# One head per contraction tile, with the causal mask and the negated maxima as rows of the query and key tiles

**Trace summary.** The page is one execution under the profiler, slowest core; times in us unless marked ns, Lnnn a source line. Parts: engine busy times, 40 slices in busy tenths (PEclk is TensorE's granted clock), DMA queues, the critical chain, the costliest instruction groups (busy, mean ns, idle before and its releaser), DMA issues.

```text
span 2762.2 us, 68104 instructions
## 1 busy us (share of the span) xinstructions
PE 2363.5 (86%) x22960; PEld 1762.1 (64%) x22960; DVE 1983.9 (72%) x3969; ACT 1664.1 (60%) x4088; POOL 1214.5 (44%) x1469
## 2 busy tenths in 40 slices
PE   3698999988899998899999888999886666579999
PEld 1566667766666776666667666666655444456688
DVE  3777776777777777777777777777776667557763
ACT  1566766657676666666666566666555556576610
POOL 4454444435444544544454444444443445752000
PEclk8899999999999999999999999999998888889999
DMA  6332332233233223323332232233123223433300
GB/s 148 76 68 61 73 55 47 47 64 82 50 76 61 50 47 63 82 48 65 65 58 47 62 56 48 61 67 61 36 48 65 55 54 77 73 120 124 107 9 24
DMA packets 171532, 178.04 MB, mean 64 GB/s; under 512 B 37136, under 2 KB 145552, under 8 KB 171152
## 3 DMA queue, kind: packets, MB, share of 16 engines
q1 hardware_dynamic: 167056, 164.77, 28.1%
q0 software_dynamic: 4096, 8.53, 1.1%
HBM read 125.01 MB, written 48.23 MB: 63 GB/s over the span
## 4 chain that ended last, share of the span: by engine, by line
PE 62%; DVE 16%; issue 11%; ACT 5%; DMA 3%; POOL 2%; DVEq 1%; SPq 1%; ACTq 0%; POOLq 0%
PE ps_c L840 14%; PE ps_c L849 12%; PE ps_a L765 4%; PE ps_c L929 4%; DVE a_x L954 3%; PE ps_a L746 3%; PE ps_st L849 3%; PE ps_s L703 3%; PE ps_s L706 3%; PE ps_st L717 3%; PE ps_st L718 3%; DVE negm L1032 3%; PE ps_c L787 2%; PE ps_a L757 2%; DVE c_x L954 1%
## 5 line engine op out<-in xcount | busy, mean ns | idle before, releaser
L529 POOL TENSOR_TENSOR pr_lo<-pr 128x512 f16<-128x512 f32 x640 | 695.0, 1086 | 1124.5 <-ACT pr L626 1051.7
L597 ACT ACTIVATE shift<-mask_ts,negm 128x128 bf16<-128x128 bf16 x2560 | 811.7, 390 | 199.5 <-DVE negm L1032 199.0
L1032 DVE TENSOR_REDUCE negm<-ps_s 128x4 f32<-128x512 f32 x640 | 436.8, 683 | 267.9 <-PE ps_s L706 267.1
L626 ACT ACTIVATE pr<-ps_st 128x512 f32<-128x512 f32 x640 | 371.4, 580 | 107.7 <-PE ps_st L718 107.6
L717 PE MATMUL ps_st<-ident,shift 128*128 128x128 bf16 x2560 | 375.5, 227 | 45.8 <-ACT shift L597 45.7
L840 PE MATMUL ps_c<-c_xt,w1s 128*128 128x512 f16 x1728 | 401.1, 383 | 9.6 <-DVE act L1122 4.8
L718 PE MATMUL ps_st<-qs,ks 128*128 128x128 f16 x2560 | 375.4, 226 | 4.1 <-issue 4.1
L849 PE MATMUL ps_c<-w2s,hid 128*128 128x256 f16 x3072 | 356.1, 272 | 0.2
L717 PEld LDWEIGHTS ps_st<-ident,shift 128*128 128x128 bf16 x2560 | 259.9, 102 | 91.6 <-ACT shift L597 52.5
L703 PE MATMUL ps_s<-mask_ts,ident 128*128 128x512 bf16 x640 | 257.4, 402 | 64.7 <-DMA ks<-stack_d 49.0
L849 PEld LDWEIGHTS ps_c<-w2s,hid 128*128 128x128 f16 x3072 | 290.7, 98 | 33.8
(11 more groups left out here) (127 smaller groups left out, 3865.1 us busy)
## 6 DMA issues: line engine op xcount, KB each, us to landing
stack_d<-qk_hl SPq DMA_DIRECT2D x80, 512.0 KB, 2.8
qs<-stack_d SPq DMA_DIRECT2D x160, 256.0 KB, 5.0
ks<-stack_d SPq DMA_DIRECT2D x320, 128.0 KB, 5.0
raw_f<-in_L_tok_w_dram SPq DMA_DIRECT2D x8, 1024.0 KB, 6.0
raw_f<-in_L_ffn_W_dram SPq DMA_DIRECT2D x8, 1024.0 KB, 5.3
pr<-in_L_ffn_W_dram SPq DMA_DIRECT2D x7, 1024.0 KB, 6.1
out_dram<-x SPq DMA_DIRECT2D x8, 512.0 KB, 3.1
tokens_d<-c_x SPq DMA_DIRECT2D x4, 512.0 KB, 6.1
```

What stands on the lines that cost most here:

```text
L529: nc.gpsimd.tensor_tensor(pr_lo[:, s % 4].rearrange("p h t -> p (h t)"), flat, hi_view(flat), ALU.subtract).then_inc(p_lo, 1)
L597: last = nc.scalar.activation(shift[:, u % 2, h, :], mask_ts[:, :], ACT.Identity, bias=negm[:, u % 4, h:h + 1])
L626: nc.scalar.activation(pr[:, s % 4], ps_st[s % 2][:], ACT.Exp, scale=SCORE).then_inc(p_exp, 1)
L1032: V.tensor_reduce(negm[:, u % 4, :], ps_s[u % 2][:], AX_X, ALU.max, negate=True).then_inc(mx, 1)
```

**Old kernel.**

| | before |
| --- | --- |
| median of 3 runs | 2763.69 us (2761.02 to 2767.04) |
| the profiled execution, span | 2762.2 us |
| TensorE busy | 2363.5 us, 86% of the span |
| TensorE weight loads | 1762.1 us, 64% |
| VectorE busy | 1983.9 us, 72% |
| ScalarE busy | 1664.1 us, 60% |
| GpSimd busy | 1214.5 us, 44% |
| the chain that ended last | TensorE 62%, VectorE 16%, issue 11%, ScalarE 5%, DMA 3% |
| DMA queue q1 | 167056 packets, 164.77 MB, 28.1% of 16 engines |

**Task.**

```python
def _L0_tok_ref(idx, ...):
    x = tok_emb[idx] + pos_emb[:t]
    for l in range(L):                                   # L = 4
        h = _layernorm(x, ln1_w[l], ln1_b[l])
        q = (h @ wq[l]).reshape(b, t, H, HD)             # H = 16, HD = 16
        k = (h @ wk[l]).reshape(b, t, H, HD)
        v = (h @ wv[l]).reshape(b, t, H, HD)
        scores = jnp.einsum('bthd,bshd->bhts', q, k) * scale
        scores = jnp.where(causal_mask, scores, -jnp.inf)
        attn = jax.nn.softmax(scores, axis=-1)
        ctx = jnp.einsum('bhts,bshd->bthd', attn, v).reshape(b, t, D)
        x = x + (ctx @ w_proj[l] + b_proj[l])
        h2 = _layernorm(x, ln2_w[l], ln2_b[l])
        x = x + jax.nn.relu(h2 @ w1[l] + b1[l]) @ w2[l] + b2[l]
    return x
# reference(): h = tower(x); h = h + rotary_attention(norm(h)); h = h + experts(norm(h))
```

**Change tried.** Each head now has its own contraction tile of 128 rows: 48 data rows (three products of 16), 64 rows that carry the causal mask together with one constant row, and four rows for the negated maxima. Since 48 data rows leave room for the mask of only 64 of the 128 tokens, query and key tiles exist in two copies, one for each half of the tokens, and each score matmul streams 64 columns instead of 128 or 256. The score matmuls need no separate mask matmul, and the transposed ones no separate matmul of shifts. A small matmul with the identity transposes the maxima to rows, and one ScalarE instruction copies them into four rows of the query tile, where four instructions had made 128 x 128 tiles of mask plus shift. The tiles are no longer double-buffered by step but loaded in halves of two sequences, each when its units of the step before are through. To make room, several buffers share memory, and the constant rows are built at the start.

```diff
@@ -65,7 +65,12 @@
 LOADS_A, LOADS_C = 7 * 16, 5 * 16
-STACK_Q, STACK_K = 4 * 16, 8 * 16
+HF = 2
+COMBOS = 3
+DATA, SHIFT_ROW, BIG_ROW, ZERO_ROW, MASK_SPLIT = COMBOS * HD, 96, 116, 120, 48
+LOAD_Q, LOAD_K = (2 * COMBOS + 1) * 16, 2 * COMBOS * 16
+HALF_UNITS = UNITS // HF
+BIG, MASK_UNIT, SHIFT_UNIT = 61440.0, 2.0 ** -80, 32768.0
 SPLITS = 5
...
@@ -142,34 +145,44 @@
     c_rs = sb("c_rs", [P, GB], F32)
-    a_x = sb("a_x", [P, GB, D], F32)
-    c_x = sb("c_x", [P, GB, D], F32)
+    rows32 = sb("rows32", [P, GB, D], F32)
+    a_x = c_x = rows32
+    act32 = rows32[:, :, :].rearrange("p b d -> p (b d)").rearrange("p (a n) -> p a n", n=N5)
     a_xt = sb("a_xt", [P, KD, 2, N5], F16)
     c_xt = sb("c_xt", [P, KD, 2, N5], F16)
+    cxt = c_xt
     qk_hl = sb("qk_hl", [P, 2, 2, 2, N5], F16)
     rot_a, rot_b, rot = (raw_f[:, i * N5:(i + 1) * N5] for i in range(3))
-    qs = sb("qs", [P, 2, PAIRS, N5], F16)
-    ks = sb("ks", [P, 2, PAIRS, 2, N5], F16)
+    qt = sb("qt", [P, HF, H, 2, 2 * T], F16)
+    kt = sb("kt", [P, HF, H, 2, 2 * T], F16)
     vs = sb("vs", [P, 2, GB, H, HV], F16)
-    negm = sb("negm", [P, 4, 4], F32)
-    shift = sb("shift", [P, 2, 4, T], BF16)
+    negw = sb("negw", [P, 2, P], BF16)
     pr = sb("pr", [P, 4, 4, T], F32)
...
     cx = sb("cx", [P, GB, D], F32)
-    cxt = sb("cxt", [P, KD, 2, N5], F16)
-    act32 = sb("act32", [P, 2, N5], F32)
     hid = sb("hid", [P, 2, KF, N5], F16)
-    e_w1s = [w1s[:, :, :, :], qs[:, 0, :, :].rearrange("p a n -> p (a n)").rearrange("p (h k n) -> p h k n", h=2, k=KD)]
-    e_w2s = [w2s[:, :, :, :], qs[:, 1, :, :].rearrange("p a n -> p (a n)").rearrange("p (h k n) -> p h k n", h=2, k=KF)]
+    early16 = hid[:, :, :, :].rearrange("p a k n -> p (a k n)")
+    early = early16.bitcast(F32)
+    pos = early[:, 0:D]
+    q_stage, k_stage = early[:, D:D + P], early[:, D + P:D + 2 * P]
+    one_hot4 = early[:, D + 2 * P:D + 2 * P + 4]
+    k_stage1 = early[:, D + 2 * P + 8:D + 3 * P + 8]
+    q_const = early16[:, 2048:2048 + 2 * P].rearrange("p (v t) -> p v t", v=2)
+    k_const = early16[:, 4096:4096 + 8 * P].rearrange("p (i v t) -> p i v t", i=4, v=2)
+    spare = qt[:, 0, :, :, :].rearrange("p h v n -> p (h v n)")
+    behind = qt[:, 1, :, :, :].rearrange("p h v n -> p (h v n)")
+    e_w1s = [w1s[:, :, :, :], behind[:, 0:2 * KD * FF].rearrange("p (h k n) -> p h k n", h=2, k=KD)]
+    e_w2s = [w2s[:, :, :, :], behind[:, 2 * KD * FF:4 * KD * FF].rearrange("p (h k n) -> p h k n", h=2, k=KF)]
     e_raw2 = pr[:, :, :, :].rearrange("p u h t -> p (u h t)").rearrange("p (k n) -> p k n", k=KF)
-    wout = ks[:, :, :, :, :].rearrange("p a b e n -> p (a b e n)").rearrange("p (c h n) -> p c h n", c=NCH, h=2)
+    wout = kt[:, :, :, :, :].rearrange("p f h v n -> p (f h v n)").rearrange("p (c h n) -> p c h n", c=NCH, h=2)
     e_raw2_0 = hid[:, 0, :, :].bitcast(F32).rearrange("p k n -> p (k n)").rearrange("p (k n) -> p k n", k=KF)
-    e_x = [c_x, a_x]
+    e_x = [rows32[:, :, :], spare[:, 0:2 * GB * D].bitcast(F32).rearrange("p (b d) -> p b d", b=GB)]
+    e_act = spare[:, 2 * GB * D:2 * GB * D + 4 * N5].bitcast(F32).rearrange("p (a n) -> p a n", a=2)
     e_row = [row1, row2]
...
@@ -306,6 +325,25 @@
+    def neg_units(n, b, A, B, slot):
+        if slot < SLOTS - 1:
+            return ((b, slot + 1),) if B else ()
+        return ((n, 0),) if A else ()
+    def head_cols(u):
+        bb = u // 4
+        return bb // 2, 4 * (u % 4), T * (bb % 2)
+    def shift_rows(u):
+        f, h0, t0 = head_cols(u)
+        cols = qt[:, f, :, :, :].rearrange("p h v (c t) -> p h (v c) t", t=T // 2)
+        first = 2 * (u // 4 % 2)
+        return cols[SHIFT_ROW:SHIFT_ROW + 4, h0:h0 + 4, first:first + 6:5, :]
     def group(g):
...
@@ -369,7 +407,27 @@
         sp.dma_start(pos[:], pos_emb[0:T, :]).then_inc(s_cst, 16)
+        sp.wait_ge(s_zero, 2)
+        for rows, dst in ((consts[0], q_stage), (consts[1], k_stage)):
+            sp.dma_start(dst[DATA:DATA + MASK_SPLIT, 0:T // 2], rows[0:MASK_SPLIT, 0:T // 2]).then_inc(s_stage, 16)
+            sp.dma_start(dst[SHIFT_ROW + 4:BIG_ROW, 0:T // 2], rows[MASK_SPLIT:T // 2, 0:T // 2]).then_inc(s_stage, 16)
+        sp.dma_start(k_stage[BIG_ROW:BIG_ROW + 1, T // 2:T], consts[1, T // 2 - 1:T // 2, T // 2:T]).then_inc(s_stage, 16)
         load_layer(0)
+        sp.wait_ge(s_qf, 2 * HF)
+        sp.wait_ge(s_kf, 8 * HF)
+        def load_half(i, par, f, which):
+            wait(sp, st_ready, (i - 1) * UNITS + HALF_UNITS * (f + 1))
+            sp.nop(nofuse=True)
+            cols = slice(2 * T * f, 2 * T * f + 2 * T)
+            if which == 0:
+                sp.dma_start(qt[SHIFT_ROW:SHIFT_ROW + 4, f, :, :, :], qt[ZERO_ROW:ZERO_ROW + 4, f, :, :, :]).then_inc(st_q[f], 16)
+            for c, hl in enumerate(((0, 0, 1), (0, 1, 0))[which]):
+                src = stack_d[par, which, :, :, hl, cols].rearrange("j (h p) n -> p (j h) n", p=HD)
+                dst, done = ((qt, st_q[f]), (kt, st_k[f]))[which]
+                for v in range(2):
+                    sp.dma_start(dst[HD * c:HD * c + HD, f, :, v, :], src).then_inc(done, 16)
...
@@ -383,25 +441,11 @@
-                wait(sp, st_q, n * STACK_Q)
-                sp.nop(nofuse=True)
-                wait(sp, st_k, n * STACK_K)
-                sp.nop(nofuse=True)
                 sp.dma_start(stack_d[par, which].rearrange("j p h n -> p j h n"), qk_hl[:, which]).then_inc(st_out, 16)
...
-                wait(sp, st_ready, (n - 1) * UNITS)
-                sp.nop(nofuse=True)
-                for c in range(4):
-                    if which == 0:
-                        rows = stack_d[par, 0, :, :, c // 2, :].rearrange("j (i p) n -> p (j i) n", p=32)
-                        sp.dma_start(qs[32 * c:32 * c + 32, par, :, :], rows).then_inc(st_q, 16)
-                    else:
-                        for e in range(2):
-                            r = 32 * c + HD * e
-                            rows = stack_d[par, 1, :, :, c % 2, :].rearrange("j (i e p) n -> e p (j i) n", e=2, p=HD)[e]
-                            sp.dma_start(ks[r:r + HD, par, :, e, :], rows).then_inc(st_k, 16)
+                load_half(n, par, 0, which)
                 if which == 0 and C == "e":
...
@@ -422,6 +466,9 @@
                     sp.dma_start(e_row[e][:], e_b2[e:e + 1, :].broadcast_to([P, D])).then_inc(m_row[e], 16)
+            if A:
+                for which in range(2):
+                    load_half(n, par, 1, which)
...
@@ -591,11 +643,10 @@
-                act.wait_ge(mx, i * UNITS + u + 1)
-                wait(act, st_ready, i * UNITS + u - 1)
-                for h in range(4):
-                    last = nc.scalar.activation(shift[:, u % 2, h, :], mask_ts[:, :], ACT.Identity, bias=negm[:, u % 4, h:h + 1])
-                last.then_inc(shifted, 1)
+                act.wait_ge(neg_ready, i * UNITS + u + 1)
+                src = ps_s[u % 2][SHIFT_ROW:SHIFT_ROW + 4, 0, :].rearrange("p (v t) -> p v t", v=2)
+                nc.scalar.activation(shift_rows(u), src.unsqueeze(1).broadcast_to([4, 4, 2, T // 2]), ACT.Copy,
+                                     scale=1.0 / SHIFT_UNIT).then_inc(shifted, 1)
...
@@ -652,7 +703,13 @@
-        act.wait_ge(s_init, 2)
+        act.wait_ge(s_kc, 4 * 2)
+        for f in range(HF):
+            for i in range(4):
+                for v in range(2):
+                    dst = kt[:, f, i:H:4, v, :].rearrange("p h (s t) -> p h s t", t=T)
+                    src = k_const[:, i, v, :].unsqueeze(1).unsqueeze(1).broadcast_to([P, 4, 2, T])
+                    nc.scalar.activation(dst, src, ACT.Copy).then_inc(s_kf, 1)
         walk(act, step)
...
@@ -694,28 +751,35 @@
-                bb, quad = u // 4, u % 4
+                f, h0, t0 = head_cols(u)
                 dst = ps_s[u % 2]
-                if u == 0:
-                    pe.wait_ge(st_q, i * STACK_Q + STACK_Q)
-                    pe.wait_ge(st_k, i * STACK_K + STACK_K)
-                wait(pe, mx, i * UNITS + u - 1)
-                mm(dst[:], ident16[:], mask_ts[:, :].unsqueeze(1).broadcast_to([P, 4, T]), start=True, stop=False)
-                for z in range(2):
-                    p = 2 * quad + z
-                    last = mm(dst[:, 2 * z:2 * z + 2, :], qs[:, pi, p, tok(bb)], ks[:, pi, p, :, tok(bb)], start=False, stop=z == 1)
+                if u % HALF_UNITS == 0:
+                    pe.wait_ge(st_q[f], i * LOAD_Q + LOAD_Q)
+                    pe.wait_ge(st_k[f], i * LOAD_K + LOAD_K)
+                wait(pe, shifted, i * UNITS + u - 1)
+                for h in range(4):
+                    for v in range(2):
+                        half_t = slice(T // 2 * v, T // 2 * v + T // 2)
+                        last = mm(dst[:, h, half_t], qt[:, f, h0 + h, v, t0:t0 + T],
+                                  kt[:, f, h0 + h, v, t0 + T // 2 * v:t0 + T // 2 * v + T // 2], start=True, stop=True)
                 last.then_inc(s_ready, 1)
+            def negatives(i, u):
+                pe.wait_ge(mx, i * UNITS + u + 1)
```

(79 more changed lines are left out.)

**After the run.** Change in run time: +2.9%.

The changed kernel takes 2845.53 us (2841.66 to 2847.88), against 2763.38 us before: a ratio of 1.0292 with a 95% interval of 1.0279 to 1.0304. By the medians it is 82 us slower. The profiled execution has a span of 2839.8 us, 77.7 us more than the one of before.

What follows compares the result with a forecast made beforehand. TensorE was taken to set the tower's pace, chains of waits the rotary steps. 2764 - 134 - 19 + 26 + 12 = 2649 us; predicted 2650 us, 2560 to 2735 in 8 of 10 cases.

Steps and rivals of the forecast that it cites:

- TensorE sheds 0.38 us a unit: Attention work of each unit on TensorE: estimated 0.86 us before and 0.48 after, 0.38 us less.
- Eleven of sixteen tower units give all of it, 134 us: Tower slots outside the feed-forward: 11 of 16 of 512 units, 352 x 0.38 = 134 us saved.
- The feed-forward slots give nothing: About 5 of 16 tower slots, where VectorE is nearly full itself: no saving counted.
- TensorE waits for the maxima it now needs a slot earlier: Where VectorE lags behind layer norms, TensorE waits for maxima; counted with the larger loads, about 26 us in all.
- The rotary units give 19 us: Rotary steps, not bound by TensorE: 128 units save perhaps 0.15 us each, 19 us.
- Loads and waits cost 26 us: Waits for maxima plus query and key loads of 3 MB a step instead of 2, in 512-byte pieces: about 26 us.
- The start costs 12 us: Building the constant rows at the start of the kernel: about 12 us added.
- The strongest way to end slower: In-order maxima wait stalls most slots, larger loads delay steps: 4 us over 40 steps beyond savings, about 2800 us; slower 0.09.

Runs made afterwards that it cites:

- the shorter maxima: VectorE's maxima taken over the first 32 of each head's 128 keys: 2773.46 us in the changed kernel, 2700.72 us in the kernel before.

**Why the prediction was wrong.**

The forecast was 2650 us, faster with a chance of 0.88; the kernel took 2845.5 us, slower by 82 us.

The main cause has two parts. The larger loads cost about 73 us: with only one of the two copies of the data rows reloaded the changed kernel took 2772.9 us instead of 2845.5, and all of the gain lay in the rotary steps (473.6 to 411.6 us in the profiled executions) and the start (76.8 to 67.5). And the work taken from TensorE, on which the forecast rested, made no net gain in the tower, which became 35 us longer: between 180 and 2000 us TensorE's busy time fell by 112 us, and its waits for VectorE rose from 106 to 225 us. That the changed kernel's tower is not bound by this work was tested: with 0.21 us of useless columns put back into each unit, about 108 us of TensorE in the tower, it grew by only 15 us.

Point by point:

- *TensorE sheds 0.38 us a unit.* Right. Matmuls of 64 columns start 29 ns apart, and a unit went from 0.88 to 0.52 us.
- *Eleven of sixteen tower units give all of it, 134 us.* This is the step that failed, and the largest error. I took TensorE's 90% of busy time as proof that it sets the pace, and counted every nanosecond of its work outside the feed-forward slots as a nanosecond of the kernel. Outside the three slots told of below, the tower's other thirteen became about 1.5 us a step shorter, some 48 us in all, and those three lost more than that. In the program the slots are closed loops: TensorE hands a bank to ScalarE, then to VectorE, and gets it back. That work taken from one member of such a loop turned into its waiting fits the waits, but no run isolates it. TensorE's wait for VectorE before the query and key projections, for instance, grew from 16.0 to 36.4 us.
- *The clock was not in the sum at all.* TensorE's busy time in the tower fell from 54.6 to 51.7 us a step, by 2.9 and not by 16 x 0.36 = 5.8. The clock stood at 1.2 GHz for 270 us of the tower instead of 137, mostly around the layer norm of the step, where TensorE was already waiting before. The transposes of the first layer norm took a median of 421 ns instead of 284. TensorE was busy for 229 of the 270 us and for 128 of the 137. A matmul of 512 columns was followed by the next after 427 ns at the lower level and 216 at the higher, so I estimate that half of this busy time is the clock's doing: 50 us more than before, or 1.6 us a step. It explains part of the missing 2.9 us and cannot explain where the forecast 134 went. More columns brought the clock up again: with the useless ones it stood at the lower level for 225 us. How much of the elapsed time the clock explains by itself was not isolated.
- *The feed-forward slots give nothing.* They gave less than nothing: three of them went from 11.0 to 13.6 us. Of VectorE's 256 subtractions of the feed-forward's low parts 119 now start while GpSimd is at work, and take 1.45 us instead of 0.68; before the change it was 5. With GpSimd's own subtraction cut to a sixteenth, the changed kernel won 133 us and the kernel before 110; the tower's loss fell from 35 to 6 us. So about 29 us of the tower's 35, and about 23 us of the whole by the medians, went with the cut. It shortens GpSimd's own work too, so that these are the meetings of the two engines is the likely reading and not a proof. The Trainium skill has the rule on its page SBUF — State Buffer, section SBUF: two separate sides: a VectorE operation with two SBUF inputs and a GpSimd operation that reads SBUF share a pair of ports, and whichever starts first holds it for its whole instruction. The trace agrees: all 119 long subtractions started while GpSimd was running, and the 64 that started less than 0.3 us ahead of it kept their 0.68 us.
- *TensorE waits for the maxima it now needs a slot earlier.* The wait was there, 70.7 us between 180 and 2000 us, and it was no cause. With that matmul moved behind the attention work of the slot the kernel took 2850.2 us, and the wait stood before the product with the values.
- *The rotary units give 19 us.* With one copy loaded the rotary steps took 411.6 us, 28 us less than before the change, so a gain of that size is there, under the loads. It is not a clean measure, since this kernel moves 1.5 MB a step where the one before moves 2, though both keep the queue about equally busy (27.5% and 28.1% of the span).
- *Loads and waits cost 26 us.* Mis-sized: the loads alone cost 73. In the rotary steps the keys come late in the step, their store waits behind the query loads (about 7 us from the store to the first load in the last six steps, 2.9 to 4.5 before the change, 2.9 to 4.3 with one copy), and the next step's scores stand until they are in. TensorE's waits for the key tile in these steps went from 46 to 74 us, and to 22.5 with one copy. In the tower the same loads cost nothing: 1988.9 us with one copy, 1982.3 with two.
- *The start costs 12 us.* It cost 7.8.
- *The strongest way to end slower: the stall for the maxima and the larger loads, about 2800 us, with a chance of 0.09.* Half of this came true. The loads did hold up the steps, in the rotary layer; the stall was no cause. It did not have the meetings with GpSimd.

What stays open: in both kernels TensorE is not full and VectorE is not either, and neither explains the tower alone. Sparing VectorE 256 us won 72 us in the changed kernel and 64 before. Why 5.8 us a step of TensorE gave no time even with GpSimd cut, when the subtractions were back at 0.70 us (tower 1861 against 1854 us), was not settled. The lower clock (181 us of the tower at the lower level against 58) can be only a part: by the estimate above it costs TensorE 49 us there, where the removed work is 186. The buffers that now share memory are an unlikely cause, since the diff adds no wait for them in the tower steps. Whether TensorE set the pace of the kernel before was not tested, since columns were added to the changed kernel alone.

**What to carry to other kernels.**

An engine that is 90% busy in a pipeline of handoffs is not thereby shown to be the bound: before counting on work taken from it, add some to it and see what the end does. Here that was done only afterwards and on the changed kernel, where TensorE was 84% busy, and 108 us of added work cost 15. Where a change swaps engine time for DMA traffic, look for the step in which the data is made late and needed early: the cost was there, and none was in the tower, though the queue was as busy in it (0.62 of the time against 0.63). And when a change shifts the phase of two engines, read the spread of each operation's durations, not only the share of busy time: a mean that rose from 698 to 1038 ns was two populations of 0.68 and 1.45 us.

**What the runs showed of the hardware.**

- The time of a packet of the load queue was not set by its size alone: 28.1% of 16 engines' span over 167056 packets is 74 ns each before, with 986 bytes on average; 57.3% over 339410 is 77 ns each after, with 625 bytes; and 27.5% over 208850 is 58 ns each with one copy loaded, with 714 bytes. In the packets' own records those of 1024 bytes before the change, three quarters of them query and key loads, took 89 ns on average, and those of 512 bytes, nearly all such loads, 83 ns in the changed kernel and 58 with one copy. So going from 1024 to 512 bytes saved little per packet while both copies were loaded.
- VectorE's normalisation of the layer norm, which reads one SBUF tensor and two columns of statistics, also lengthened beside GpSimd. Before the change it took 402 ns on average where no GpSimd operation overlapped it, and 867 where one was running when it started. Its groups had means of 842 and 595 ns before the change, and 534 and 415 ns with GpSimd's subtraction cut. This is where I take much of the 110 us to come from that the kernel before won by that cut, which no run here isolated.
- With less work TensorE was granted less clock. In the kernel before and the changed one the time at the lower level in the tower was 137 and 270 us as they stand, 58 and 181 with GpSimd's subtraction cut, and 82 and 287 with the shorter maxima; with the useless columns put into the changed kernel, 0.73 us of attention work a unit instead of 0.52, it was 225.
